# FFN normalisation: moments of 176 channels taken during the convolution, tokens transposed one tile ahead, scales and means prepared a group ahead

### What does this kernel compute?

```python
h = tok_ref(x, scharr)                                   # gray, edge filters, 16 images of 256 x 256
h = h + attn_ref(layernorm(h), gamma, beta, LR, LI, CR, CI, D)   # a long convolution per channel, and D * xn
h = h + ffn_ref(layernorm(h), w_gate, w_up, w_down)

def layernorm(x):  # over the 256 channels of a token
    m = mean(x); v = var(x)
    return (x - m) / sqrt(v + 1e-5)
def act_quant(x):  # per token
    scale = 127 / clip(max(abs(x)), 1e-5)
    return clip(round(x * scale), -128, 127) / scale
def bitlinear(x, w): return act_quant(x) @ weight_quant(w).T     # ternary weights
def ffn_ref(x): return bitlinear(silu(bitlinear(x, w_gate)) * bitlinear(x, w_up), w_down)   # 256 -> 1024 -> 256
```

### What does the change do?

- `head_stats`: after the adds of channel groups 10 to 13, VectorE takes the moments of channels 0 to 175, two tiles per instruction (even elements one tile, odd elements the other), 16 instructions for all 32 tiles. `tail_stats` takes channels 176 to 255 likewise, after the last add; `spread` combines both parts on GpSimd.
- The last channel group goes to PSUM bank 4, and its add is split: the four first tiles, then the 28 others.
- The deviations of the first four tiles move from VectorE to GpSimd.
- Tail moments of group 1, and largest and scales of group 0, are done before the first product. Later, deviations of group r+2 and scales of group r+1 are computed during group r, with double buffers.
- TensorE transposes tile c before gate and up of tile c-1; ScalarE copies the transposed tile back and quantizes the next one before silu of tile c-1.
- The sums of the down weights move ahead of the first tile.

```diff
+    HEADS_AT = {10: (0, 3), 11: (3, 7), 12: (7, 12), 13: (12, 16)}
+    CA = CG * (min(HEADS_AT) + 1)
+    STATS_IN = ({1: (0, 2), 2: (2, 4)}, {0: (0, 2), 2: (2, 4)})
+    LARGEST_IN = ({3: 0, 4: 1, 5: 2, 6: 3}, {1: 0, 3: 1, 5: 2, 6: 3})
+    SCALES_IN = 6
+    CENTRE = ({1: (4, 8), 2: (8, 10), 3: (10, 12), 4: (12, 14), 5: (14, 16)}, {0: (8, 10), 2: (10, 12), 4: (12, 14), 5: (14, 16)})
...
+            def spread(r, cols, centred):
+                tiles = slice(GT * r + cols.start, GT * r + cols.stop)
+                d, v, t, y = (fr[:, r % 2, i, cols] for i in range(4))
+                (head_mean, head_m2), (tail_mean, tail_m2) = ([m[:, tiles, i] for i in (1, 2)] for m in (head_m, tail_m))
+                tt(d, head_mean, tail_mean, ALU.subtract)
+                if centred:
+                    ts(t, d, -CA / H, None, ALU.mult)
+                    pool.tensor_tensor(nmean[:, r % 2, cols], t, tail_mean, op=ALU.subtract).then_inc(s_mean, 1)
...
+            first_deviations()
             deviations(0)
+            deviations(1)
+            group_scales(0)
             for n in range(NT + 1):
                 if n > LAG:
                     add_down(n - LAG - 1)
                 r, c = divmod(n, GT)
-                if r == 0 and c == 3:
-                    group_scales(0)
-                if r < NT // GT - 1:
-                    if c == (1 if r else 4):
-                        deviations(r + 1)
-                    if c == 7:
-                        group_scales(r + 1)
+                if r < NT // GT - 2 and c == 5:
+                    deviations(r + 2)
+                if r < NT // GT - 1 and c == 7:
+                    group_scales(r + 1)
...
             def step(r, c, tiles_left=True, centred=None):
+                first = r == 0 and c == 1
                 if from_start(r, c, LAG + 1):
                     y_scale(r, c - LAG - 1)
+                if tiles_left:
+                    x_back(r, c)
+                if tiles_left and GT * r + c < NT - 1:
+                    x_quantize(r, c + 1)
+                if centred is not None and first:
+                    centre(r, *centred)
                 if from_start(r, c, 1) and (tiles_left or c == 0):
                     silu(r, c - 1)
-                if tiles_left:
-                    x_back(r, c)
-                if tiles_left and not (isinstance(r, int) and GT * r + c == NT - 1):
-                    x_quantize(r, c + 1)
-                if centred is not None:
+                if centred is not None and not first:
                     centre(r, *centred)
...
             def step(r, c, tiles_left=True):
+                if tiles_left:
+                    x_transpose(r, c)
                 if from_start(r, c, 1) and (tiles_left or c == 0):
                     gate_up(r, c - 1)
-                if tiles_left:
-                    x_transpose(r, c)
...
+            def add_tiles(g, tiles):
+                dst = h[:, tiles, g * CG:(g + 1) * CG]
+                return V.scalar_tensor_tensor(out=dst, in0=natural_bank(g).rearrange("p (c t) -> p t c", t=NT)[:, tiles], scalar=ksc[:, 4:5],
+                                              in1=dst, op0=ALU.mult, op1=ALU.add)
+            def head_stats(first, stop):
+                dve.wait_ge(s_cadd, CA // CG)
+                for i in range(first, stop):
+                    V.bn_stats(head_st[:, i, :], h[:, 2 * i:2 * i + 2, 0:CA].rearrange("p t w -> p w t"))
+            def tail_stats(i):
+                return V.bn_stats(tail_st[:, i, :], h[:, 2 * i:2 * i + 2, CA:].rearrange("p t w -> p w t"))
...
+                add_tiles(NG - 1, slice(FIRST, NT)).then_inc(s_cadd, 1)
+                dve.wait_ge(s_cadd, NG)
+                for i in range(FIRST // 2, GT // 2):
+                    stats(0, i)
+                dve.wait_ge(s_dev, 1)
+                link(V.tensor_tensor(an, fam[:, cols], fr[:, 0, 3, cols], op=ALU.mult))
...
+                for i in range(GT // 2):
+                    stats(1, i)
+                for i in range(FIRST, GT, 2):
+                    largest(0, i)
+                last_scales(0)
```

More of the change, by code:

```diff
@@ L2 @@
 from contextlib import ExitStack
-from itertools import chain, islice
 import concourse.bass as bass
@@ L68, in build_vit_block @@
     LAG = 5
[L69 to L73, removed]
+    HEADS_AT = {10: (0, 3), 11: (3, 7), 12: (7, 12), 13: (12, 16)}
+    CA = CG * (min(HEADS_AT) + 1)
+    CB = H - CA
+    STATS_IN = ({1: (0, 2), 2: (2, 4)}, {0: (0, 2), 2: (2, 4)})
+    LARGEST_IN = ({3: 0, 4: 1, 5: 2, 6: 3}, {1: 0, 3: 1, 5: 2, 6: 3})
+    SCALES_IN = 6
+    CENTRE = ({1: (4, 8), 2: (8, 10), 3: (10, 12), 4: (12, 14), 5: (14, 16)}, {0: (8, 10), 2: (10, 12), 4: (12, 14), 5: (14, 16)})
     FINE = 16
@@ L204, in build_vit_block @@
         nri = sb("nri", [P, 8], i32)
-        fst = sb("fst", [P, GT, 6], fp32)
-        fmv = sb("fmv", [P, GT], fp32)
+        head_st = sb("head_st", [P, NT // 2, 6], fp32)
+        tail_st = sb("tail_st", [P, NT // 2, 6], fp32)
+        head_m, tail_m = (m[:, :, :].rearrange("p a (e k) -> p (a e) k", e=2) for m in (head_st, tail_st))
+        fmv = sb("fmv", [P, 3, FIRST], fp32)
         fam = sb("fam", [P, GT], fp32)
-        fr = sb("fr", [P, 5, GT], fp32)
+        fr = sb("fr", [P, 2, 4, GT], fp32)
         xr = sb("xr", [P, GT], fp32)
-        fri = sb("fri", [P, GT], i32)
-        nmean = sb("nmean", [P, GT], fp32)
+        nmean = sb("nmean", [P, 2, GT], fp32)
         half_power = sb("half_power", [P, 8], fp32)
@@ L298, in build_vit_block @@
         s_fst = sem("s_fst")
+        s_fst0 = sem("s_fst0")
         s_mean = sem("s_mean")
@@ L350, in from_start @@
             return not isinstance(g, int) or GT * g + c >= lag
[L352 to L372, removed]
         def tokens_of(u):
@@ L380, in cen_slots, with natural_bank @@
             return cen[:, bass.ds((r % 2) * GT + i, count), :]
+        def natural_bank(g):
+            return bank[4 if g == NG - 1 else 6 + g % 2]
         def state_slot(i):
@@ L698, in _ @@
                 add_bias(i)
[L700 to L714, removed]
+            def spread(r, cols, centred):
[6 more added lines that the diff above has]
+                    pool.tensor_tensor(nmean[:, r % 2, cols], t, tail_mean, op=ALU.subtract).then_inc(s_mean, 1)
+                tt(v, head_m2, tail_m2, ALU.add)
+                tt(d, d, d, ALU.mult)
                 ts(v, v, 1.0 / H, EPS, ALU.mult, ALU.add)
[L716 to L719, removed]
+                ts(d, d, CA * CB / H ** 2, None, ALU.mult)
+                tt(v, v, d, ALU.add)
                 tt(y, v, half_power[:, cols], ALU.pow)
@@ L723, in deviations, with first_deviations @@
                 ts(t, t, -0.5, 1.5, ALU.mult, ALU.add)
+            def first_deviations():
+                pool.wait_ge(s_fst0, 1)
+                cols = slice(0, FIRST)
+                spread(0, cols, False)
+                y, t = fr[:, 0, 3, cols], fr[:, 0, 2, cols]
+                pool.tensor_tensor(y, y, t, op=ALU.mult).then_inc(s_dev, 1)
+            def deviations(r):
+                cols = slice(FIRST if r == 0 else 0, GT)
+                pool.wait_ge(s_fst, (GT * (r + 1) - FIRST) // 2)
+                if r >= 2:
+                    pool.wait_ge(s_gsc, 3 * (r - 1))
+                    pool.wait_ge(s_cen, GT * (r - 1) - FIRST)
+                spread(r, cols, True)
+                y, t = fr[:, r % 2, 3, cols], fr[:, r % 2, 2, cols]
                 tt(y, y, t, ALU.mult)
@@ L730, in group_scales @@
                 pool.wait_ge(s_xsc, r + 1)
-                y, an = fr[:, 1, cols], fr[:, 3, cols]
+                an, y = fr[:, r % 2, 0, cols], fr[:, r % 2, 3, cols]
                 tt(an, fam[:, cols], y, ALU.mult)
@@ L969, in centre @@
                     nc.scalar.activation(cen_slots(r + i // GT, i % GT, 1), h[:, bass.ds(GT * r + i, 1), :], ACT.Identity,
-                                         bias=nmean[:, i % GT:i % GT + 1]).then_inc(s_cen, 1)
+                                         bias=nmean[:, (r + i // GT) % 2, i % GT:i % GT + 1]).then_inc(s_cen, 1)
             def step(r, c, tiles_left=True, centred=None):
+                first = r == 0 and c == 1
                 if from_start(r, c, LAG + 1):
                     y_scale(r, c - LAG - 1)
+                if tiles_left:
[4 more added lines that the diff above has]
+                    centre(r, *centred)
                 if from_start(r, c, 1) and (tiles_left or c == 0):
                     silu(r, c - 1)
-                if tiles_left:
-                    x_back(r, c)
-                if tiles_left and not (isinstance(r, int) and GT * r + c == NT - 1):
-                    x_quantize(r, c + 1)
-                if centred is not None:
+                if centred is not None and not first:
                     centre(r, *centred)
+            down_sums()
             x_quantize(0, 0)
[L985 to L989, removed]
+            for r in range(NT // GT):
                 for c in range(GT):
```

(89 more changed lines are left out.)

### What does the profiler show before the change?

One profiled execution on the slowest core, in us unless ns is written; L12 is line 12 of the kernel. 1 busy time (PEld: TensorE's weight loads), 2 busy tenths in 40 slices (PEclk: granted clock), 3 DMA queues, 4 the chain that ended last, 5 costly groups with the idle time before them and its releaser, 6 DMA issues.

```text
span 297.3 us, 5452 instructions
## 1 busy us (share of the span) xinstructions
PE 231.3 (78%) x1840; PEld 133.9 (45%) x1840; DVE 226.4 (76%) x407; ACT 175.2 (59%) x291; POOL 195.0 (66%) x322
## 2 busy tenths in 40 slices
PE   0599969899913599798888276489699778979974
PEld 0144425344401376575677123246356444646642
DVE  4759999997855767465452889789879978979992
ACT  5535444489548614929384346576687479657740
POOL 7551842479888899965680013866786788587771
PEclk9999999999986599999999869959979999999999
DMA  6989937370099999999953000334427452645767
GB/s 209 261 229 298 300 112 214 113 243 1 36 218 218 328 217 219 208 220 217 195 96 74 0 0 1 71 71 70 108 42 172 107 107 64 149 106 121 155 154 206
DMA packets 80234, 44.07 MB, mean 148 GB/s; under 512 B 44621, under 2 KB 79821, under 8 KB 80207
## 3 DMA queue, kind: packets, MB, share of 16 engines
q1 hardware_dynamic: 80200, 43.74, 64.4%
q10 hardware_dynamic: 10, 0.03, 0.0%
HBM read 29.31 MB, written 4.49 MB: 114 GB/s over the span
## 4 chain that ended last, share of the span: by engine, by line
DVE 30%; POOL 24%; issue 17%; PE 11%; ACT 7%; SPq 6%; DMA 4%; POOLq 0%; ACTq 0%; DVEq 0%
POOL toe L743 6%; PE psum L1101 4%; DVE z L1474 4%; POOL h L759 3%; DVE ptm L1611 3%; POOL zlo L628 3%; DMA img<-in_x_dram 3%; DVE psum L1397 3%; POOL fr L539 3%; DVE st L1424 2%; DVE toe L1607 2%; DVE gray_b L1402 2%; DVE h L1410 2%; POOL nr L539 2%; PE psum L1115 2%
## 5 line engine op out<-in xcount | busy, mean ns | idle before, releaser
L1013 PE MATMUL psum<-mixed,bparts 128*128 128x512 f16 x288 | 66.3, 389 | 14.6 <-POOL mixed L622 10.9
L1013 PEld LDWEIGHTS psum<-mixed,bparts 128*128 128x128 f16 x288 | 28.0, 99 | 50.8 <-issue 19.7
L743 POOL TENSOR_SCALAR toe<-toe,ptm 128x1024 f16<-128x1024 f32 x31 | 34.7, 1121 | 21.4 <-DVE ptm L1623 19.4
L946 ACT ACTIVATE raw<-psum,gsc 128x1024 f32<-128x1024 f32 x32 | 35.5, 1110 | 18.4 <-POOL gsc L736 8.1
L1607 DVE TENSOR_TENSOR toe<-psum,raw 128x1024 f32<-128x1024 f32 x30 | 36.6, 1219 | 10.3 <-ACT raw L946 8.9
L1160 PE MATMUL psum<-wgT,mixed 128*128 128x512 bf16 x128 | 35.6, 403 | 10.7 <-ACT mixed L934 10.6
L1611 DVE TENSOR_REDUCE ptm<-toe 128x1 f32<-128x1024 f32 x30 | 36.4, 1212 | 0.5
L1524 DVE SCALAR_TENSOR_TENSOR h<-psum,ksc,h 128x512 f32<-128x512 f32 x16 | 14.6, 912 | 28.6 <-PE psum L1115 24.3
L1160 PE MATMUL psum<-wuT,mixed 128*128 128x512 bf16 x128 | 35.5, 403 | 0.0
L622 POOL TENSOR_TENSOR mixed<-gray_b,mixed 128x512 f16<-128x512 f32 x16 | 18.1, 1133 | 24.3 <-ACT mixed L816 24.2
L1179 PE MATMUL psum<-wdT,toe 128*128 128x256 f16 x256 | 34.1, 277 | 0.0
(11 more groups left out here) (229 smaller groups left out, 491.2 us busy)
## 6 DMA issues: line engine op xcount, KB each, us to landing
img<-in_x_dram SPq DMA_DIRECT2D x16, 768.0 KB, 6.5
toe<-filters SPq DMA_DIRECT2D x14, 512.0 KB, 9.7
out_dram<-h SPq DMA_DIRECT2D x32, 128.0 KB, 2.0
toe<-filters SPq DMA_DIRECT2D x14, 256.0 KB, 10.1
raw<-in_L_ffn_w_gate_dram SPq DMA_DIRECT2D x1, 1024.0 KB, 7.3
img<-in_L_ffn_w_up_dram SPq DMA_DIRECT2D x1, 1024.0 KB, 12.0
img<-in_L_ffn_w_down_dram SPq DMA_DIRECT2D x1, 1024.0 KB, 14.7
gray_b<-filters SPq DMA_DIRECT2D x2, 512.0 KB, 10.5
```

Source lines behind the costliest of these rows:

```text
L743: pool.tensor_scalar(pq[:, n % QR, :], prod[:, n % PR, :], ptm[:, 2, n % TR:n % TR + 1], HMAGIC, op0=ALU.mult, op1=ALU.add).then_inc(s_pq, 1)
L946: nc.scalar.activation(gate[:, c % 2].rearrange("p (j n) -> p j n", j=2), psum[:, 0:2, :], ACT.Silu, scale=gsc[:, 0, bass.ds(n, 1)]).then_ ...
L1013: last = T.matmul(dst, bparts[:, bp, 3 * o + dx, :], gparts[:, u % PS, gp, :, dx:dx + H], start=(dx + i == 0), stop=(dx + i == 4))
```

### How fast was the old version?

| | before |
|---|---|
| device time, median of 3 | 299.31 us |
| profiled execution, time | 299.12 us |
| profiled execution, span | 297.3 us |
| busy: PE / DVE / ACT / POOL | 231.3 / 226.4 / 175.2 / 195.0 us |
| mean granted TensorE clock | 0.948 |
| shares of the chain that ended last: DVE / POOL / issue / PE / ACT | 30 / 24 / 17 / 11 / 7% |

### What was expected?

VectorE was taken to pace the FFN: 0.7 us earlier start, 8 us less work and 5 us fewer waits, almost 14 us, less 4 to 5 us for GpSimd, left a 9.3 us gain: 290.0 us, range 286.5 to 294.0.

### What happened to the run time?

Faster: a run takes 2.8% less time than it did.

The changed kernel takes 290.9 us (median of 4 runs, 290.35 to 291.44) against 299.21 us before (298.8 to 299.37): a ratio of 0.9724, 95% interval 0.9703 to 0.9746. The profiled execution takes 290.35 us, its span is 288.5 us, the mean granted clock 0.952.

A forecast was written before the change was run, and what follows sets the result against it.

The forecast's parts named there:

- VectorE paces the FFN, so work taken from it comes back as time: In the FFN, VectorE works nearly always from the first product on, except while silu waits for scales; work removed shortens it.
- The work that leaves the stretch: Behind the first product, some 8 us of VectorE's moments, largest values and scales leave, being done ahead of it.
- Waits, 5 us saved: In the FFN, product waits for silu (8.9 us) and silu's for GpSimd's scales (8.1) mostly go: 5 us of VectorE's idle.
- 4 to 5 us charged for GpSimd's preparation: In the FFN, GpSimd's preparation of a group still blocks its product quantization and VectorE waits for buffers: 4 to 5 us lost.
- Head moments at no price: In the convolution, three to five head moments of about half a microsecond fit VectorE's idle before each add, costing nothing.
- the first product 0.7 us earlier: After the last add, work leaving VectorE outweighs preparation put ahead of the first product, which starts 0.7 us earlier.
- The floor of 2.82 us a tile in the last group: In the last group, without moments, two tiles take 5.64 us; 2.82 us a tile is a floor TensorE and ScalarE share.
- the tail stays: After the last product, the time to the kernel's end was forecast to remain unchanged.

### Why was the prediction right, and where not?

The forecast was 290.0 us (286.5 to 294.0); measured were 290.9 us against 299.21, a ratio of 0.9724 (0.9703 to 0.9746). Time and direction were right; the reason was half of it. That the number came so close is in part luck: the first product was forecast 0.7 us earlier and came 0.39 later, the waits were to give about 0.6 us net and gave 1.43, and these two errors offset each other.

- **Main cause.** What the first two groups of eight tiles, 0 and 1, need is prepared before the pipeline runs. VectorE's tail moments of group 1 and its largest values and scales of group 0 stand ahead of the first product, in a time when VectorE would wait 2.83 us for silu. GpSimd's deviations of group 1, 5.0 us of small instructions in a row, stand ahead of its first quantization at 184.21 us. With nothing prepared ahead, but head moments in the convolution and transposes ahead kept, the kernel took 298.8 us, 0.9983 of before (0.9962 to 1.0005): the gain was gone. With this first preparation back, and groups 2 and 3 prepared only in the group just before them, it took 292.8 us, 6.0 us less: VectorE had about 3.9 us less work behind the first product and 1.7 us less idle, while TensorE's clock was granted alike (two stretches of about 3.3 us at half speed in either). And with GpSimd's two preparations that remain in the loop of the changed kernel cut to the means, without the square roots, it took 286.0 us: they still cost 4.9 us.
- **"VectorE paces the FFN, so work taken from it comes back as time": this step failed as stated.** The prediction added VectorE's saved work to the waits saved as if each stood alone. With nothing prepared ahead VectorE had 4.5 us less work than before between first and last product (92.15 against 96.66 us) and 3.5 us more idle (16.56 against 13.03): work taken from the engine became waiting for silu. Silu stood on ScalarE behind a tile's quantization that waited for VectorE's scales (3.1 us of VectorE's idle), behind centrings that waited for GpSimd's means (5.9 us), and behind scales that follow a preparation on GpSimd (2.5 us). The first of these comes from the order with transposes ahead, and the head moments without that order were not measured, so its share stays open. The head moments' worth depends on the preparation: with it they are worth 4.1 us (294.97 us with them put back behind the convolution); without it, head moments and transposes together gave 0.4 us, within the interval of nothing. The rest of the change pays without the head moments, 4.2 us.
- **The work that leaves the stretch, 8 us in the forecast: right in size.** VectorE works 88.93 us there in place of 96.66, 7.73 us less.
- **Waits, 5 us saved and 4 to 5 us charged for GpSimd's preparation: right in sum, but other waits than it named.** VectorE's idle in the stretch falls by 1.43 us, from 13.03 to 11.60. The forecast had it wait for silu and silu for GpSimd's scales; before the change that cost VectorE only 1.8 us (tiles 16 and 24), while 6.1 us (tiles 4, 10 and 18) came from centrings ahead of silu that waited for GpSimd's means. The 6.1 us went. The idle where silu waits for group scales grew to 3.3 us (tiles 8 and 16), and 4.1 us are new, 1.37 before each of tiles 6, 14 and 22, where ScalarE waits for the next group's quantization scale with a ready silu behind it. With that one order turned the kernel took 291.2 us, no less, because other waits grew. The charge is right in size, as the 4.9 us above show, but VectorE doesn't wait for buffers as forecast: of 9.5 us of idle before its products 9.3 end with silu. Silu of tile 16 idles 3.35 us until scales that end at 231.84 us, behind a preparation that ran from 220.49 to 225.57.
- **Head moments at no price and the first product 0.7 us earlier: wrong.** It starts 0.39 us later, at 176.77 us. The moments were taken as half a microsecond each; in the convolution five took 4.27 us, VectorE had no idle from 159.39 us on, and the last group's add to the first four tiles ended at 166.89 us, where the whole last add had ended at 166.10 before. Put behind the convolution, each moment took 0.50 to 0.54 us.
- **The floor of 2.82 us a tile in the last group: right.** Products 24 to 31 take 19.53 us against 19.44, and the tail stays at 11.2 us. That TensorE and ScalarE set this floor, as forecast, was not tested; VectorE itself works 18.24 of the 19.53 us.
- **Transposes one tile ahead**: with them alone put back the kernel took 293.0 us, 0.9801 of before (0.9738 to 0.9864), which overlaps the changed kernel's interval. Their share stays open between nothing and some 2 us.

### What carries over to other kernels?

An engine that is nearly always busy isn't yet the pace: before counting work taken from it as time, ask what it will wait for once it comes sooner, and look for an engine whose program puts a long chain of small instructions ahead of what the next stage needs. A balance of busy and idle over a stretch tells where time went and not why; undoing each part by itself showed parts worth 7.9, 4.1 and up to 2 us in a gain of 8.3: what a part is worth depends on which others are there. The best place for preparation is a time in which its engines have to wait anyhow, such as the start of a pipeline.

### What was not expected of the hardware?

- The same moments instruction (128 partitions, 352 elements) takes 0.50 to 0.54 us in one place and up to 1.91 us in another. The long ones stand in the convolution: in the changed kernel 1.21 us at 155.5, 1.15 at 159.4, 1.91 at 161.3 and 1.24 at 162.4 us. All six kernels with head moments in the convolution have long ones there, the longest of each 1.91 to 2.02 us. GpSimd works at 155.5 us, but is idle from 157 us to the end of the convolution, where the longest stand. So the page "SBUF — State Buffer" of the Trainium skill, section "SBUF: two separate sides", which names the port that VectorE shares with GpSimd as the one place where engines' accesses collide and says that a DMA cannot slow a compute instruction, doesn't explain those. The DMA share (time of packets over that of 16 engines; packets overlap, so it can pass 1) was 1.14 from 159 to 160.5 us, but 0.26 from 160.5 to 163.3, where the longest one ran. The cause stays open.
- A chain of small instructions on GpSimd is expensive by its length: 13 operations take 5.0 us on 128 by 8 values and 4.4 us on 128 by 4, with 0.07 us or so between them. The power alone takes 1.66 us for 8 columns and 1.03 us for 4; most of the others take 0.20 to 0.25 us.
- TensorE's granted clock falls from full (2.4 GHz) to half (1.2 GHz) more than once in the FFN. Behind the first product it was 0.50 around 193.2 to 199.9 and 217.1 to 220.4 us before, and around 189.2 to 192.4 us only in the changed kernel; ahead of the first fall TensorE's matmuls were busy 9.93 of 16.10 us before and 8.37 of 13.10 after. In the run with nothing ahead it was at half in two stretches of about 3.3 us, and group 0 took 32.47 us against 33.03 before. VectorE's products waited for TensorE 1.3 us in all before and not at all in the changed kernel; what the clock costs otherwise was not separated.
